# An alignment in two parts: scores at a period's end, sums in the middle of the next

### What is the reference?

```python
# alignment: x against its context
attn = softmax(einsum('bsd,btd->bst', x, ctx))
ti = einsum('bst,btd->bsd', attn, ctx)
x0 = tanh(concat([x, ti]) @ trans_W + trans_b) + x
# three layers; keys and values are ctx in layer 0, then the encoding itself
q, k, v = x0, ctx, ctx
for i in range(3):
    Q, K, V = relu(q @ Wq[i] + bq[i]), relu(k @ Wk[i] + bk[i]), relu(v @ Wv[i] + bv[i])
    out = softmax(heads(Q) @ heads(K).T / 8) @ heads(V)   # 4 heads, masked rows
    enc = layer_norm(out + q, gamma[i], beta[i])
    enc = leaky_relu(enc @ Wff[i] + bff[i], 0.2) + enc
    q = k = v = enc
```

### What was edited?

The alignment gets two parts. A unit opened in period k has its context split in the middle of that period, its scores after the feed-forward, and its exponentials and its x's high and low parts at the period's end. In period k + 1 it closes: the softmax's end on VectorE, the turn into bank 7, the sums in banks 0 and 1 (free once slots 0 and 1 of the attention have been copied), the tanh and the addition, all before the row and the feed-forward. Periods 0, 1 and 2 open. The low part of a first encoding is made right after its high part, at the end of the period before its projection. In periods that attend over layer 0, the variance and the centering stand in front of the two maxima on VectorE.

```diff
         BANK_MIX = 2
-        BANK_NATURAL, BANK_K, BANK_AL_X = 4, 4, 4
+        BANK_NATURAL, BANK_K = 4, 4
         BANK_Q, BANK_AL_SCORES = 5, 5
         BANK_V, BANK_ROW = 6, 6
-        BANK_ZT, BANK_FF = 7, 7
+        BANK_ZT, BANK_FF, BANK_AL_TURN = 7, 7, 7
+        BANK_AL_X = 0
...
+                def opened_at(k):
+                    if k == -1:
+                        return unit(0, 0, 1) if isinstance(it, int) and it == 0 else None
+                    if k == 0:
+                        return unit(it, 0, 2)
+                    return unit(it + 1, 0, k - 1) if k in (1, 2) else None
...
-                aligned = None
                 k = l * CHAINS + c
-                if k == 1:
-                    aligned = unit(it, 0, 2)
-                elif k in (2, 3):
-                    aligned = unit(it + 1, 0, k - 2)
+                opening, closing, closed = opened_at(k), opened_at(k - 1), opened_at(k - 2)
+                if k == 0:
+                    closing = None
 
...
-                step("align_split", aligned)
+                step("align_sent", closed)
                 step("scores_0", attend)
-                step("maxes_0", attend)
+                if attend is not None and attend.l == 0:
+                    step("spread", feed)
+                    step("maxes_0", attend)
+                else:
+                    step("maxes_0", attend)
+                    step("spread", feed)
                 step("values_0", attend)
                 step("scores_1", attend)
-                step("spread", feed)
-                step("encode_first_low", project)
                 step("exps_0", attend)
                 step("values_1", attend)
-                step("maxes_1", attend)
+                if attend is not None and attend.l == 0:
+                    step("center", feed)
+                    step("maxes_1", attend)
+                else:
+                    step("maxes_1", attend)
+                    step("center", feed)
                 step("exps_1", attend)
                 step("natural", project)
+                step("align_taken", opened_at(k - 1))
                 step("queries", project)
-                step("center", feed)
                 step("norm", feed)
+                step("align_rest", closing)
                 step("natural_out", project)
                 step("norm_out", feed)
                 step("values_out", attend)
@@ -287,22 +295,29 @@
                 step("turn_2", attend)
                 step("turn_3", attend)
                 step("norm_parts", feed)
+                step("align_split", opening)
                 step("queries_out", project)
                 step("keys", project)
+                if closing is not None:
+                    step("normed", feed)
+                    step("turned", attend)
+                step("align_turn", closing)
+                step("keys_out", project)
+                step("align_turn_out", closing)
+                step("align_out", closing)
                 step("row", project)
-                step("keys_out", project)
                 step("row_out", project)
-                step("align_split_low", aligned)
+                step("align_add", closing)
+                step("align_turned", closing)
                 step("feed", feed)
                 step("feed_out", feed)
-                step("align_scores", aligned)
+                step("align_scores", opening)
                 step("leak", feed)
-                step("align_probs", aligned)
+                step("align_probs", opening)
                 step("encode", feed)
                 step("mix", attend)
-                step("align_turn", aligned)
-                step("align_out", aligned)
                 step("encode_first", coming)
+                step("align_parts", opening)
...
                 pe.wait_ge(cthi_rd, u.b + 1)
                 pe.wait_ge(ctlo_rd, u.b + 1)
 
-                pe.wait_ge(al_pt_rd, u.b)
                 if projected_with(u) is not None:
                     pe.wait_ge(q_rd, projected_with(u))
+                else:
+                    pe.wait_ge(cw_rd, u.b)
...
             def align_turn(u):
                 pe.wait_ge(al_p_rd, u.b + 1)
+                if in_first_round(u):
+                    pe.wait_ge(al_pt_rd, u.b)
+                for s in range(ST):
+                    mm = pe.transpose(ps[0:T_CTX, BANK_AL_TURN, s * P:(s + 1) * P], align_p[:, s, :], ident[:])
+                mm.then_inc(al_pt_mm, 1)
+            def normed(u):
+                pe.wait_ge(lnt_rd, u.n * DT + DT)
+            def turned(u):
+                pe.wait_ge(ptd_rd, u.n * 2 + 1)
+                pe.wait_ge(pta_rd, u.n * 2 + 1)
+            def align_turned(u):
+                pe.wait_ge(al_pt_rd, u.b + 1)
+            def align_taken(u):
                 pe.wait_ge(cw_rd, u.b + 1)
-                for s in range(ST):
-                    mm = pe.transpose(ps[0:T_CTX, BANK_AL_SCORES, s * P:(s + 1) * P], align_p[:, s, :], ident[:])
-                mm.then_inc(al_pt_mm, 1)
+            def align_sent(u):
+                pe.wait_ge(th_rd, u.b * DT + DT)
 
             def align_out(u):
                 pe.wait_ge(xhi_rd, u.b + 1)
                 pe.wait_ge(xlo_rd, u.b + 1)
-                pe.wait_ge(th_rd, u.b * DT)
-                if projected_with(u) is not None:
-                    pe.wait_ge(kraw_rd, projected_with(u) * DT)
-                for m in range(DT):
+                if in_first_round(u):
+                    pe.wait_ge(th_rd, u.b * DT)
+                for m in range(DT):
+                    out = ps[:, BANK_AL_X + m, 0:S]
                     for k in range(DT):
-                        three(bank2(BANK_AL_X)[:, m, :], wa_hi[:, k, m * P:(m + 1) * P], wa_lo[:, k, m * P:(m + 1) * P],
-                              xt_hi[:, k, :], xt_lo[:, k, :], k == 0, False)
+                        three(out, wa_hi[:, k, m * P:(m + 1) * P], wa_lo[:, k, m * P:(m + 1) * P], xt_hi[:, k, :], xt_lo[:, k, :],
+                              k == 0, False)
                     if m == 0:
+                        pe.wait_ge(cw_rd, u.b + 1)
                         pe.wait_ge(al_pt_rd, u.b + 1)
-                    mm = pe.matmul(bank2(BANK_AL_X)[:, m, :], cw[0:T_CTX, m * P:(m + 1) * P], align_pt[0:T_CTX, :],
-                                   start=False, stop=True)
-                mm.then_inc(al_x_mm, 1)
+                    pe.matmul(out, cw[0:T_CTX, m * P:(m + 1) * P], align_pt[0:T_CTX, :], start=False, stop=True).then_inc(al_x_mm, 1)
...
 
                 pe.wait_ge(kraw_rd, u.n * DT)
-                if aligned_last(u) is not None:
-                    pe.wait_ge(th_rd, aligned_last(u) * DT)
...
                 pe.wait_ge(q_rd, u.n)
-                if aligned_last(u) is not None:
-                    pe.wait_ge(al_pt_rd, aligned_last(u))
...
-            def align_split(u):
+            def align_parts(u):
                 act.wait_ge(batch_in[u.c], u.it * 48 + 48)
-                act.wait_ge(al_x_mm, u.b)
+                act.wait_ge(al_x_mm, u.b * DT)
                 act.activation(xt_hi[:], xt[u.c][:], ACT.Copy).then_inc(xhi_rd, 1)
...
-            def align_turn(u):
+            def align_turn_out(u):
                 act.wait_ge(al_pt_mm, u.b + 1)
-                act.wait_ge(al_x_mm, u.b)
-                act.activation(align_pt[0:T_CTX, :], ps[0:T_CTX, BANK_AL_SCORES, 0:S], ACT.Copy).then_inc(al_pt_rd, 1)
+                act.activation(align_pt[0:T_CTX, :], ps[0:T_CTX, BANK_AL_TURN, 0:S], ACT.Copy).then_inc(al_pt_rd, 1)
 
             def align_out(u):
-                act.wait_ge(al_x_mm, u.b + 1)
                 act.wait_ge(x0_rd, u.b * DT)
                 for m in range(DT):
-                    act.activation(th[:, m, :], bank2(BANK_AL_X)[:, m, :], ACT.Tanh, bias=col(COL_BT, 0, m)).then_inc(th_rd, 1)
+                    act.wait_ge(al_x_mm, u.b * DT + (m + 1))
+                    act.activation(th[:, m, :], ps[:, BANK_AL_X + m, 0:S], ACT.Tanh, bias=col(COL_BT, 0, m)).then_inc(th_rd, 1)
...
-            def align_split_low(u):
+            def align_parts(u):
                 pool.wait_ge(xhi_rd, u.b + 1)
                 pool.tensor_tensor(xt_lo[:], xt[u.c][:], xt_hi[:].bitcast(F32), ALU.subtract).then_inc(xlo_rd, 1)
 
-            def align_out(u):
+            def align_add(u):
                 for m in range(DT):
                     pool.wait_ge(th_rd, u.b * DT + (m + 1))
                     pool.tensor_tensor(x0[u.c][:, m, :], th[:, m, :], xt[u.c][:, m, :], ALU.add).then_inc(x0_rd, 1)
 
-            def encode_first_low(u):
-                if u.l > 0:
-                    return
+            def encode_first(u):
                 for m in range(DT):
                     pool.wait_ge(x0hi_rd, u.b * DT + (m + 1))
                     pool.tensor_tensor(enc_lo[u.c][:, m, :], x0[u.c][:, m, :], enc_hi[u.c][:, m, :].bitcast(F32), ALU.subtract
@@ -743,7 +776,7 @@
...
                 dve.wait_ge(al_sc_mm, u.b + 1)
```

(19 more changed lines are left out.)

### What did one profiled run look like?

The page is one execution under the profiler, slowest core; times in us unless marked ns, Lnnn a source line. Parts: engine busy times, 40 slices in busy tenths (PEclk is TensorE's granted clock), DMA queues, the critical chain, the costliest instruction groups (busy, mean ns, idle before and its releaser), DMA issues.

```text
span 3166.5 us, 73019 instructions
## 1 busy us (share of the span) xinstructions
PE 2897.9 (92%) x23552; PEld 2667.6 (84%) x23552; DVE 2261.7 (71%) x8029; ACT 1926.7 (61%) x5889; POOL 1092.9 (35%) x1540
## 2 busy tenths in 40 slices
PE   4999898999999998999999998999999998989885
PEld 4989898988889898988889898988888898988874
DVE  4767776777777777777777776777777777767673
ACT  2656666666666665666666665666666666666552
POOL 1333333333333333333433333333333333333321
PEclk8999999999999999999999999999999999999996
DMA  2000000000000000000000000000000000000000
GB/s 78 7 22 7 27 5 24 6 22 14 15 22 7 28 1 27 5 24 14 15 22 7 28 1 28 5 24 14 15 20 9 22 7 28 5 24 9 9 11 4
DMA packets 62462, 52.39 MB, mean 17 GB/s; under 512 B 20451, under 2 KB 62115, under 8 KB 62117
## 3 DMA queue, kind: packets, MB, share of 16 engines
q1 hardware_dynamic: 62116, 47.69, 5.1%
HBM read 30.89 MB, written 16.78 MB: 15 GB/s over the span
## 4 chain that ended last, share of the span: by engine, by line
PE 60%; issue 14%; DVE 12%; ACT 7%; POOL 7%; DMA 0%; POOLq 0%; SPq 0%; ACTq 0%; DVEq 0%
PE ps L384 12%; PE ps L547 10%; PE ps L385 9%; PE ps L386 9%; PE ps L512 7%; PE ps L531 6%; PE ps L557 3%; POOL final L737 2%; DVE ff L885 2%; PE ps L447 2%; PE ps L431 1%; DVE ln_lo L880 1%; DVE nmax L818 1%; ACT ff L682 1%; DVE ln_hi L877 1%
## 5 line engine op out<-in xcount | busy, mean ns | idle before, releaser
L662 ACT ACTIVATE prob<-ps,nmax 128x256 f32<-128x256 f32 (+1 forms) x1536 | 524.2, 428 | 464.2 <-DVE nmax L818 464.1
L818 DVE TENSOR_REDUCE nmax<-ps 128x2 f32<-128x512 f32 (+1 forms) x768 | 397.9, 560 | 71.6 <-PE ps L512 69.5
L824 DVE COPY prob_t<-ps 128x512 f32<-128x512 f32 (+1 forms) x384 | 231.0, 601 | 145.5 <-PE ps L531 137.3
L531 PE MATMUL ps<-ident,prob 128*128 128x128 f32 (+1 forms) x2560 | 312.9, 274 | 0.3 <-ACT prob L662 0.3
L729 POOL TENSOR_TENSOR std<-var,half 128x2 f32<-128x2 f32 x192 | 134.7, 701 | 462.5 <-DVE var L832 459.5
L531 PEld LDWEIGHTS ps<-ident,prob 128*128 128x128 f32 (+1 forms) x2560 | 288.1, 143 | 0.7 <-ACT prob L662 0.7
L675 ACT ACTIVATE ln_t<-ps,cols 128x256 f32<-128x256 f32 x384 | 196.1, 562 | 144.2 <-PE ps L557 144.2
L384 PE MATMUL ps<-ln_hi,w_hi 128*128 128x256 f32 x768 | 238.3, 310 | 40.3 <-DVE ln_lo L880 40.3
L808 DVE TENSOR_SCALAR none_keep<-any_keep 128x1 f32<-128x1 f32 x192 | 29.6, 154 | 280.0 <-ACT keep_row L647 280.0
L885 DVE SCALAR_TENSOR_TENSOR ff<-ff 128x256 f32<-128x256 f32 x384 | 177.4, 501 | 65.5 <-ACT ff L682 65.5
L682 ACT ACTIVATE ff<-ps,cols 128x256 f32<-128x256 f32 x384 | 161.2, 471 | 95.3 <-PE ps L386 95.3
(11 more groups left out here) (246 smaller groups left out, 9324.5 us busy)
## 6 DMA issues: line engine op xcount, KB each, us to landing
out_t<-final SPq DMA_DIRECT2D x64, 256.0 KB, 2.6
xt_a<-in_x_t SPq DMA_DIRECT2D x22, 256.0 KB
xt_b<-in_x_t SPq DMA_DIRECT2D x21, 256.0 KB
xt_c<-in_x_t SPq DMA_DIRECT2D x21, 256.0 KB
prob_t<-in_w_qkvf SPq DMA_DIRECT2D x6, 512.0 KB, 4.2
ct_a<-in_ctx_t SPq DMA_DIRECT2D x22, 77.0 KB
cn_a<-in_ctx_n SPq DMA_DIRECT2D x22, 77.0 KB
ct_b<-in_ctx_t SPq DMA_DIRECT2D x21, 77.0 KB
```

What stands on the lines that cost most here:

```text
L531: mm = pe.transpose(bank2(j)[0:n, b, s * P:(s + 1) * P], prob[:, s, j, t:t + n], ident[:])
L662: act.activation(prob[:, s, j, 0:n], bank2(2 * s + j // 2)[:, j % 2, 0:n], ACT.Exp, bias=nmax[:, s, j:j + 1]).then_inc(p_rd, 1)
L818: dve.tensor_reduce(nmax[:, s, 2 * pair:2 * pair + 2], bank2(2 * s + pair)[:, :, 0:n], AX.X, ALU.max, negate=True).then_inc(max_rd, 1)
L824: dve.tensor_copy(prob_t[0:n, j, 0:nb, :], bank2(j)[0:n, 0:nb, :]).then_inc(ptd_rd, 1)
```

### How fast was the old version?

| | before |
|---|---|
| time, median of three | 3166.71 us (3161.48 to 3181.35) |
| profiled execution: its time, its span | 3168.32 us, 3166.5 us |
| TensorE matmuls, busy | 2897.9 us (92%) |
| VectorE, busy | 2261.7 us (71%) |
| ScalarE, busy | 1926.7 us (61%) |
| GpSimd, busy | 1092.9 us (35%) |
| mean granted clock | 0.974 |

### What did the forecast say?

TensorE was taken to bound the kernel: 3167 - 199 (stops) + 57 (copy) + 20 (smaller waits) = 3045 us; with two thirds of the clock's 37 us back, 3020 us, range 2955 to 3095.

### What happened to the run time?

Faster: a run takes 1.3% less time than it did.

| | before | after |
|---|---|---|
| time, median of four | 3168.32 us | 3127.34 us |
| ratio, 95% interval | | 0.9865 (0.9833 to 0.9898) |
| span of the profiled execution | 3166.5 us | 3125.8 us |
| TensorE matmuls, busy | 2897.9 us | 2889.9 us |
| mean granted clock | 0.974 | 0.987 |

The change took 41 us off, about 1.3%; 147 were forecast.

What follows compares the result with a forecast made beforehand.

Steps and rivals of the forecast that it cites:

- The stops that were to go, 199 us: TensorE's waits before the queries (119 us), the turn of the alignment's probabilities (39.3) and the feed-forward (40.3) would go.
- The clock, 25 us of a possible 37: Granted clock of 0.90 in one period loses 1.8 us a round, 37 us over 21 rounds; two thirds come back.
- 57 us for ScalarE's copy: TensorE waits for the turned probabilities, copied after the queries' and keys' outputs: 0.9 us for each of 63 alignments.
- 20 us for all others: Smaller new waits of TensorE, for banks 0 and 1 and the centered rows, would cost 20 us together.
- The way to end slower, 4 us of waiting in ScalarE's queue at each closing: 63 closings at 4 us, 252 us, eat the 199 us; kernel takes about 3220 us; slower had chance 0.04.

### Why was the prediction right in its direction and wrong in its size?

**The stops that were to go, 199 us: right in the main.** TensorE's waits for the low part of a first encoding, for the alignment's probabilities and for the normed rows' low part fell from 199 us to 22 (3.4 + 18.8). The kernel before, with only the low part made a period early, already took 3089.1 us instead of 3173.7, so the largest part of this term is real.

**The clock, 25 us of a possible 37: right.** The period that had run at a granted clock of 0.90 ran at 1.00 after the change; in it the matmuls of the sums had started 0.21 us apart behind a stop of 1.35 us for the alignment's probabilities, and 0.12 us apart in other periods. With that stop gone the clock stayed up; the mean went from 0.974 to 0.987. With the low part made early and nothing else, this stop remained, and so did the clock (0.971 to 0.976); with the sums put back behind the mix and the stop gone it was 0.989. Which feature of the stop decides stays open: a stop of 3.0 us for a low part, some 40 us earlier, left the clock at 1.00. Executions of the kernel before took 3197 us at a mean clock of 0.961 and 3163 us at 0.976; at that rate the rise is worth some 30 us, an estimate. So most of the 41 us that the change gained is the clock's, and the new waits ate nearly all that the removed ones gave.

**The new waits, 57 us for ScalarE's copy and 20 us for all others: the step that failed is the 20 us.** The copy's term was nearly right (43.0 us at the matmuls, 53.9 at the weight loads). The 20 us, meant for two banks and the centered rows, were not. The waits for residual rows, turned slot and natural encodings alone came to 88 us (52.2 + 18.9 + 17.1), more at the weight loads. The turned slot's copy, which frees a bank, took nearly all of the 20 by itself; residual rows and natural encodings had no term. Two things were overlooked:

- The change also moves the variance and the centering ahead of the maxima on VectorE. The forecast had no term for it. It put the second exponentials about 1 us behind the start of the centered rows, and what ScalarE does after them in a closing period comes late: the natural encodings by 1.5 us, the queries' outputs and with them the alignment's copy by 0.9 us. With VectorE's old order put back, and nothing else, the kernel took 3072.0 us: 55 us of the 107 by which the forecast was missed.
- The sums behind the mix had covered VectorE's residual rows. In front of the feed-forward they cover its wait of 0.6 us and uncover these: 52 us. With the sums put back behind the mix this wait fell to 1.1 us, but the waits for the normed rows' low part and the centered rows rose by 26 and 40 us, and the kernel took 3096.5 us, 31 less than the change. What this wait costs once both queue orders are changed was not measured.

**The main cause of the small gain is the order in two queues.** 104 us of what the change had removed were given back in two places, one of which (the copy, 57 us) stood in the forecast's sum and the other (VectorE's order) did not. With the copy of the alignment's turned probabilities put ahead of ScalarE's outputs of queries and keys the kernel took 3073.4 us; with VectorE's maxima ahead of the centering 3072.0 us; with both 3023.0 us. Neither edit changes any work, only the order in which an engine takes its instructions. That 3023 lies beside the forecast's 3020 is luck: without its 57 us for the copy the same sum gives 2963 us.

The Trainium skill, in "TensorE: Matmul & The Clock Gate", section "Architectural detail: the array is 16× 32×32, not 1× 128×128", says that the queues of ScalarE and VectorE are strictly first in, first out. The trace agrees: the copy's input was there at about 1052.13 us, and the copy ran at 1052.88, behind ScalarE's outputs of queries and keys, 0.87 and 0.58 us, that stood ahead of it.

**The way to end slower, 4 us of waiting in ScalarE's queue at each closing: did not happen in that size.** The turn waited up to 0.6 us for the slot's copy and the sums up to 0.9 us for their own copy.

### What carries over to other kernels?

When work moves to another place in a schedule of several engines, make two lists: what it covered where it stood, and what stands ahead of its helpers in each other engine's queue where it goes. Price the second by the start times in the timeline, one row for each instruction ahead of the helper; here two orders were worth 104 us, more than twice the change itself. And try the smallest part of a bundle alone: the early low part gave 85 us, the bundle 41.

### What did the runs show of the hardware that had not been expected?

The small addition to the standard deviation on VectorE (128x2 elements) takes 0.16 us as a rule, but took up to 0.68 us before the change; after it the longest was 0.17 us (the line's durations: ns min, median, max, first and last start). Before:

```profile
L865 DVE TENSOR_SCALAR std_eps<-std x192: 158/160/682, 75.1 to 3153.9; 128x2 f32<-128x2 f32 x192
```

After:

```profile
L900 DVE TENSOR_SCALAR std_eps<-std x192: 158/160/171, 70.9 to 3113.2; 128x2 f32<-128x2 f32 x192
```

In one slow case GpSimd's subtraction for a low part ran from 1066.95 us, two instructions in 1.41 us, and the addition from 1067.01 to 1067.69, about to the end of the first of the two. With the low part of a first encoding made a period early, and nothing else, the subtraction no longer stood there and the longest addition took 0.17 us. The Trainium skill, in "SBUF — State Buffer", section "🔬 SBUF: two separate sides", describes a port pair that GpSimd shares with VectorE (with its two-port modes and its instructions with two inputs from SBUF) and that one holds for a whole instruction while the other stands still. The trace fits that; that the port is the cause, no run here shows.

A stop of TensorE is also longer than its row of matmuls says: the copy's wait is 43.0 us there, 53.9 us at the weight loads, and taking it away, by letting ScalarE copy first, gave 54 us.
